# Causal masks as products on TensorE for all key tiles, and the low halves of the gated activations on GpSimd

## The chip, the cores and the metric

The kernel runs on one core of one Trainium2 chip. The metric is device time of one execution in microseconds (us). Before the change three runs took 2172.05, 2172.14 and 2174.50 us; the median is 2172.14 us.

## The reference, cut to what matters

The input x has 2 sequences of 1024 tokens with 1024 features. One layer norm feeds two branches, and their product is added to x:

```python
xn = layernorm(x)
s = attention(xn, wq, wk, wv, wo)        # 32 heads of 32, 8 key/value heads, rotary, causal softmax
g = silu(ffn(xn, 4-bit weights))         # gate/up to 2752, h = silu(gate) * up, then down to 1024
out = x + s * g
```

The causal mask adds minus infinity to every score whose key lies after its query, ahead of the softmax. The feed-forward weights are stored as 4-bit numbers with a scale and a zero for each group, and are rebuilt on the chip.

## The kernel before, in words

Every product of the kernel is made of float16 or bfloat16 pairs: a float32 value is split into a high half (the value rounded) and a low half (the value minus its rounding), and three matmuls, high by high, high by low and low by high, make one product. So whatever feeds TensorE needs two steps after the arithmetic: a copy that rounds (on ScalarE) and a subtraction (on VectorE or GpSimd).

The program has three parts. `project_qkv` normalises x and makes queries, keys and values (up to about 288 us). `attend_and_expand` does two things side by side: the attention of 2 x 32 = 64 heads, and the gate and up products of the feed-forward, cut in 22 tiles of 128 hidden features times 4 blocks of 512 tokens, which makes 88 units. `finish` projects the attention's result and makes the down product; a part of its preparation (sums of quarters of the down weights, "items", in `scalar_tail`, `vector_tail` and `gpsimd_tail`) is done within the later steps of the middle part.

The middle part is a list of 90 steps, written out by hand for every engine. Step k holds head k (while there is one, k < 64) and unit k (k < 88). Each step has 8 slots; slot i holds key tile t = ORDER[i] of the head, in the order 7, 0, 6, 1, 5, 2, 4, 3. In a slot TensorE makes the scores of that key tile for all queries from t * 128 on (line 1076), a pair of row maxima products for a later head (line 1052), the products of the probabilities of the previous head with the values (lines 1099 to 1103) and six matmuls of the unit (line 1136: slots 0 to 3 gate, 4 to 7 up). Scores have two PSUM banks, so a score chunk waits until ScalarE has taken the chunk two before it (`exp_done`). ScalarE makes the exponentials into `probs` (line 1188), and between them the unit's Silu (line 1219, in slot 4, with a table load before and after it) and its high half (line 1229, in slot 2 of the next step). VectorE takes the maxima (lines 1275 and 1278), multiplies gate and up into `h` (line 1351) and rebuilds weights (lines 1293 to 1322). GpSimd makes the low halves of the probabilities (line 1430, `low`, one for each key tile), those of the rebuilt weights (lines 1401 and 1406, `pool_low`, followed by indirect DMAs that gather the next scales), and some of the items (lines 2114 and 2118).

The block of 128 keys by 128 queries on the diagonal has to be masked for each key tile. For the last four tiles in ORDER (5, 2, 4, 3) TensorE adds the mask into the PSUM bank: a second matmul with `maskb` as the weights and `ident` as the moving operand, 128 columns (line 1079). For the first four (7, 0, 6, 1, the list `ZEROED`) the scores are left unmasked, and GpSimd sets the 128 x 128 block of the exponentials to zero with an affine_select (line 1425), waits for its own instruction (`causal`) and then subtracts.

The unit's low half is formed on VectorE (line 1360, `hidden`, in slot 4 of the next step). It signals `hlo_done`. Two queues wait for that: SyncE stores both halves (`store_hidden`, waits through the helper of line 79, issues at line 950) ahead of everything else in its step but the shifts that feed the next maxima; and ScalarE's Silu two units later, which writes the same buffer of `h`.

Of the kernel before, what the change touches and what calls it, by code (L numbers as in the profile page):

```python
# [8 lines left out]
ALU = mybir.AluOpType  # L9
# [9 lines left out]
P = 128  # L19
# [3 lines left out]
ST = S // P  # L23
# [40 lines left out]
def at(m, u, off, unroll=2):  # L64

    k = u + off
    return m + k // unroll, k % unroll


def inside(m, u, n, unroll=2):  # L70

    return not isinstance(m, int) or 0 <= unroll * m + u < n
# [34 lines left out]
def tile_width(j):  # L107

    return FLAST if isinstance(j, int) and j == FTILES - 1 else P
# [660 lines left out]
def attend_and_expand(nc, ctx, small, last_high, drained, q_d, k_d, v_d, o_d, ident, maskb, qT, kT, qk_loaded, vn, v_loaded, probs, p_lo, o, o_stored,  # L770
# [6 lines left out]
    R = 2 * REP  # L777
    NU = TC * FTILES
    M = NU // R
    ORDER = [7, 0, 6, 1, 5, 2, 4, 3]  # L780
    SC = [(t, max(c, t * P), c + BANK) for t in ORDER for c in range(t * P // BANK * BANK, S, BANK)]
    NC = len(SC)
# [4 lines left out]
    MX_BANKS = 3  # L787
    WIDE = ST - 1
    START = {t: sum(S - k * P for k in ORDER[:i]) - t * P for i, t in enumerate(ORDER)}
    ZEROED = ORDER[:ST // 2]  # L790
    HELD = (NH // R + 1) * R
    AHEAD = [(j, half) for j in range(1, 6) for half in range(2)]
    AHEAD = dict(zip([(0, 1)] + AHEAD + [(6, 0), (8, 0), (8, 1), (9, 0)], range(NM + 3)))
    with ExitStack() as mem:
        def sb(name, shape, dt):
            return mem.enter_context(nc.sbuf_tensor(name, shape, dt))

        def sem(name):
            return ctx.enter_context(nc.semaphore(name))
# [7 lines left out]
        h = sb("h", [P, 2, BANK], F32)  # L807
        hT = sb("hT", [P, 2, 2, BANK], F16)
# [14 lines left out]
        shift_loaded = [sem(f"shift_loaded{i}") for i in range(2)]  # L823
        sc_ready = sem("sc_ready")
        exp_done = sem("exp_done")
        causal = sem("causal")
        lo_done = sem("lo_done")
        p_used = sem("p_used")
        o_copied = sem("o_copied")
# [10 lines left out]
        hhi_done = sem("hhi_done")  # L840
        hlo_done = sem("hlo_done")
# [4 lines left out]
        def head(m, r):  # L846
            return R * m + r

        def exists(m, r):
            return inside(m, r, NH, R)  # L850
# [4 lines left out]
        def unit(m, r):  # L855

            if not inside(m, r, NU, R):
                return None
            return 2 * m + r // TC, r // TC % 2, r % TC
# [34 lines left out]
        def chunks_to(t):  # L894

            return max(i + 1 for i, c in enumerate(SC) if c[0] == t)

        def steps(step):

            for k in range(NU + 2):  # L900
                step(*at(0, 0, k, R))

        def count(m, r):
            return R * m + r
# [155 lines left out]
        def tensor(pe):  # L1060
            def scores(m, r, i):
                if not exists(m, r):
                    return
                hd, u, q = head(m, r), r // REP, r % REP
                if i == 0 and r == 0 and isinstance(m, int) and m == 0:
                    pe.wait_ge(ones_set, 1)
                if i == 0 and r % 2 == 0:
                    pe.wait_ge(shift_loaded[r // 2 % 2], 64 * ((R // 4) * m + r // 4 + 1))
                for n, (t, c, e) in enumerate(SC):
                    if t != ORDER[i]:  # L1070
                        continue
                    if not isinstance(m, int) or NC * hd + n >= SC_BANKS:
                        pe.wait_ge(exp_done, NC * hd + n + 1 - SC_BANKS)
                    bank = sc_ps[n % SC_BANKS]
                    added = c == t * P and t not in ZEROED
                    last = pe.matmul(bank[:, 0:e - c], kT[0:STACK + 1, u, t * P:(t + 1) * P],  # L1076
                                     qT[0:STACK + 1, u, q, c:e], start=True, stop=not added)
                    if added:
                        last = pe.matmul(bank[:, 0:P], maskb[:, BANK - P:BANK], ident[:, :], start=False, stop=True)  # L1079
                    last.then_inc(sc_ready, 1)  # L1080
# [258 lines left out]
        def vector(dve, tail):  # L1339
            def gated(m, r):  # L1340
                if not unit(m, r):
                    return
                j, _, t = unit(m, r)
                wt, e, q = tile_width(j), count(m, r), r % 2
                if wt == P:
                    dve.wait_ge(up_ready, e + 1)
                    up = up_ps[:, :]
                else:
                    up = (up_ps if t % 2 else gate_ps)[wt:2 * wt, :]
                dve.wait_ge(silu_done, e + 1)  # L1350
                dve.scalar_tensor_tensor(h[0:wt, q, :], up, H_SCALE / W_SCALE, h[0:wt, q, :], ALU.mult, ALU.mult  # L1351
                                         ).then_inc(h_done, 1)

            def hidden(m, r):
                if not unit(m, r):
                    return
                j, _, t = unit(m, r)
                wt, e, q = tile_width(j), count(m, r), r % 2
                dve.wait_ge(hhi_done, e + 1)
                dve.tensor_tensor(hT[0:wt, q, 1, :], h[0:wt, q, :], hT[0:wt, q, 0, :], ALU.subtract  # L1360
                                   ).then_inc(hlo_done, 1)

            def wo_low(m, r):

                if not isinstance(m, int) or not 0 <= R * m + r - (HELD - 2) < KT:
                    return
                s = R * m + r - (HELD - 2)
                dve.wait_ge(whi_done, s + 1)
                dve.scalar_tensor_tensor(w[:, 1, s, :], w_in[:, s % WO_STAGE, :], W_SCALE, w[:, 0, s, :],
                                         ALU.mult, ALU.subtract).then_inc(wlo_done, 1)  # L1370

            def step(m, r):
                for i in range(ST):
                    if maxima_at(m, r, i):
                        dve_maxima(dve, *maxima_at(m, r, i))
                    if i == 0:
                        gated(*at(m, r, -1, R))
                    if i == 4:
                        hidden(*at(m, r, -1, R))
                    for slot, kind, n, j, u, number in rounds(m, r):  # L1380
                        if i == slot - 2:
                            dve_nibbles(dve, kind, n, j, number)
                        if i == slot:
                            dve_rebuild(dve, kind, n, j, u, number)
                    if i in (2, 6):
                        tail(dve, R * m + r, i // 4 + 1)
                if count(m, r) == 0:
                    drained(dve)
                    for q in range(REP):
                        last = dve.memset(o[:, :, 0, q * VW + VH:(q + 1) * VW], 0.0)  # L1390
                    last.then_inc(zeros_set, 1)
                wo_low(m, r)
                tail(dve, R * m + r, 0)

            steps(step)
# [20 lines left out]
        def gpsimd(pool, tail):  # L1416
            def low(m, r, n):
                if not exists(m, r):
                    return
                t = ORDER[n]  # L1420
                if t in ZEROED:
                    first = [k for k, c in enumerate(SC) if c[0] == t][0]
                    pool.wait_ge(exp_done, NC * head(m, r) + first + 1)
                    block = probs[:, r % 2, START[t] + t * P:START[t] + (t + 1) * P]
                    pool.affine_select(out=block, in_=block, pattern=[[1, P]], compare_op=ALU.is_ge, fill=0.0, base=0,
                                       channel_multiplier=-1).then_inc(causal, 1)
                    pool.wait_ge(causal, len(ZEROED) * head(m, r) + n + 1)
                pool.wait_ge(exp_done, NC * head(m, r) + chunks_to(t))
                c = slice(START[t] + t * P, START[t] + S)
                pool.tensor_tensor(p_lo[:, r % 2, c], probs[:, r % 2, c], p_hi[:, r % 2, c], ALU.subtract  # L1430
                                   ).then_inc(lo_done, 1)

            def lows(m, r, at_slot):
                for slot, kind, n, j, u, number in rounds(m, r):
                    if slot == at_slot:
                        pool_low(pool, kind, n, j, u, number)

            def step(m, r):
                low(m, r, 0)
                low(m, r, 1)  # L1440
                lows(*at(m, r, -1, R), 7)
                tail(pool, R * m + r, 1)
                low(m, r, 2)
                low(m, r, 3)
                tail(pool, R * m + r, 2)
                low(m, r, 4)
                low(m, r, 5)
                lows(m, r, 3)
                tail(pool, R * m + r, 3)
                low(m, r, 6)  # L1450
                low(m, r, 7)
                tail(pool, R * m + r, 4)

            steps(step)
# [882 lines left out]
```

## Time and profile before

| | us |
|---|---|
| median of three runs | 2172.14 |
| the profiled execution | 2170.03 |
| its span | 2168.3 |
| PE busy | 2139.3 |
| POOL busy | 1469.4 |
| DVE busy | 1523.9 |
| ACT busy | 947.8 |

PE is TensorE, PEld its weight loads, DVE VectorE, ACT ScalarE, POOL GpSimd, SP SyncE. The span goes from the first to the last instruction; the profiled execution is longer by what lies around it. Busy time counts an engine's own instructions, not its waits. A PE instruction's length runs to the modelled end of its pipeline, so that two neighbours overlap, and the pace of PE is read from one start to the next. The heads run from 288 to about 1360 us, the units alone from there to 1589 us; then `finish` has TensorE to itself.

### The profile page before, as it was taken

How to read it: one execution, taken by the hardware profiler on the slowest of the kernel's cores; microseconds unless marked ns; L12 is line 12 of the kernel's file. 1: busy time of each engine (PE TensorE's matmuls, PEld its weight loads, DVE VectorE, ACT ScalarE, POOL GpSimd, SP SyncE). 2: the span in 40 equal slices, each digit the busy share in tenths (PEclk: the TensorE clock that was granted, in tenths of full speed). 3: DMA queues.
4: the chain of work that ended last, by engine and by line, in shares of the span. 5: the costliest groups of instructions: out<-in, count | busy, mean ns of one | idle time of the engine just before them, and what ended most of it. 6: DMA issues, size and time to landing. Idle time of an engine off the chain costs nothing.

```text
span 2168.3 us, 38927 instructions
## 1 busy us (share of the span) xinstructions
PE 2139.3 (99%) x14848; PEld 1090.6 (50%) x14848; DVE 1523.9 (70%) x2544; ACT 947.8 (44%) x1646; POOL 1469.4 (68%) x1355
## 2 busy tenths in 40 slices
PE   7999999999999999999999999999999999999998
PEld 4555545555555555555555555444444444444443
DVE  5656768877788778877777873489868856565564
ACT  4433146666666666666666666233222221212111
POOL 4857699999999999999999999577600012323332
PEclk9999999999999999999999999999999999999999
DMA  6345223454455543555435544667569783333332
GB/s 208 107 101 128 59 64 84 92 95 89 98 104 103 100 83 90 113 103 99 74 97 105 110 74 93 136 186 217 144 203 323 248 294 113 111 112 111 112 122 87
DMA packets 295770, 270.58 MB, mean 125 GB/s; under 512 B 196540, under 2 KB 252342, under 8 KB 292512
## 3 DMA queue, kind: packets, MB, share of 16 engines
q1 hardware_dynamic: 283680, 225.81, 40.6%
q0 software_dynamic: 11904, 42.28, 7.5%
q8 instruction: 117, 1.92, 0.4%
q14 instruction: 69, 0.57, 0.1%
HBM read 177.09 MB, written 91.13 MB: 124 GB/s over the span
## 4 chain that ended last, share of the span: by engine, by line
PE 89%; DVE 4%; issue 3%; POOL 2%; DMA 2%; ACT 1%; SPq 0%; DVEq 0%; POOLq 0%; ACTq 0%
PE gu_ps L1136 33%; PE qk_ps L714 10%; PE out_ps L1779 10%; PE out_ps L1759 8%; PE sc_ps L1076 6%; PE mx_ps L1052 6%; PE dn_ps L1768 5%; PE dn_ps L1779 4%; PE o_ps L1099 4%; PE o_ps L1103 2%; PE v_ps L697 2%; DMA room<-down_scratch 1%; PE sc_ps L1079 1%; PE dn_ps L1771 1%; PE tr_ps L683 1%
## 5 line engine op out<-in xcount | busy, mean ns | idle before, releaser
L1136 PE MATMUL gu_ps<-xT,wg 128*128 128x512 f16 x4128 | 974.5, 378 | 3.4 <-DVE h L1351 3.4
L1430 POOL TENSOR_TENSOR room<-room 128x128 f16<-128x128 f32 (+7 forms) x512 | 618.8, 1225 | 26.9 <-ACT room L1188 4.6
L1136 PEld LDWEIGHTS gu_ps<-xT,wg 128*128 128x128 f16 x4128 | 368.6, 97 | 386.1 <-DVE h L1351 4.7
L1188 ACT ACTIVATE room<-sc_ps 128x512 f32<-128x512 f32 (+3 forms) x768 | 349.1, 489 | 399.3 <-PE sc_ps L1076 267.9
L2126 POOL TENSOR_TENSOR xT<-arena,xT 128x1024 f16<-128x1024 f32 x40 | 85.1, 2128 | 416.4 <-ACT xT L1894 416.4
L1076 PE MATMUL sc_ps<-arena 97*128 97x512 f16 (+3 forms) x768 | 217.8, 328 | 5.4 <-ACT room L1188 5.2
L1278 DVE TENSOR_REDUCE part<-mx_ps 128x1 f32<-128x512 f32 x256 | 164.4, 683 | 70.8 <-PE mx_ps L1052 70.8
L714 PE MATMUL qk_ps<-xT,w 128*128 128x512 f16 x960 | 212.5, 379 | 0.0
L139 POOL DMA_INDIRECT stock<-table_scratch,rows x176 | 177.6, 1009 | 40.0 <-issue 30.4
L1275 DVE CUSTOM_DVE_ANT_0 mx_ps<-mx_ps,maskb 128x128 f32<-128x128 f32 (+3 forms) x256 | 121.2, 514 | 101.4 <-PE mx_ps L1052 101.4
L1099 PE MATMUL o_ps<-arena,room 128*128 128x65 f16 x2240 | 191.2, 191 | 0.0
L1052 PE MATMUL mx_ps<-arena 96*128 96x512 f16 (+3 forms) x768 | 188.5, 325 | 0.6 <-DVE part L1278 0.5
L1103 PE MATMUL o_ps<-arena,room 128*128 128x33 f16 x2304 | 184.2, 178 | 0.0
L1099 PEld LDWEIGHTS o_ps<-arena,room 128*128 128x128 bf16 x2240 | 160.7, 97 | 23.6
L1103 PEld LDWEIGHTS o_ps<-arena,room 128*128 128x128 f16 x2304 | 148.7, 96 | 35.3
L1759 PE MATMUL out_ps<-room,arena 128*128 128x512 f16 x768 | 165.9, 379 | 0.0
L1275 DVE CUSTOM_DVE_ANT_0 mx_ps<-mx_ps,maskb,part 128x512 f32<-128x512 f32 (+3 forms) x256 | 131.7, 556 | 47.9 <-PE mx_ps L1052 47.6
L714 PEld LDWEIGHTS qk_ps<-xT,w 128*128 128x128 f16 x960 | 93.4, 98 | 108.0 <-issue 0.3
L1894 ACT ACTIVATE xT<-arena 128x1024 f16<-128x1024 f32 x40 | 42.3, 1057 | 226.5 <-DVE arena L2027 222.9
L1076 PEld LDWEIGHTS sc_ps<-arena 97*128 97x128 f16 x768 | 75.2, 98 | 101.9 <-ACT room L1188 32.7
L1759 PEld LDWEIGHTS out_ps<-room,arena 128*128 128x128 f16 x768 | 75.1, 98 | 90.6
L1401 POOL TENSOR_TENSOR wg<-wf,wg 128x512 f16<-128x512 f32 (+1 forms) x65 | 91.2, 1403 | 23.8 <-ACT wg L1164 23.7
(160 smaller groups left out, 3278.3 us busy)
## 6 DMA issues: line engine op xcount, KB each, us to landing
hidden_scratch<-hT SPq DMA_DIRECT2D x84, 256.0 KB, 3.2
o_scratch<-room SPq DMA_DIRECT2D x64, 260.0 KB, 9.5
room<-o_scratch SPq DMA_DIRECT2D x16, 1040.0 KB, 7.4
hT_in<-hidden_scratch SPq DMA_DIRECT2D x11, 1344.0 KB, 7.3
arena<-q_scratch SPq DMA_DIRECT2D x48, 256.0 KB
stock<-in_qw_d SPq DMA_DIRECT2D x42, 256.0 KB
down_scratch<-wd SPq DMA_DIRECT2D x42, 256.0 KB, 4.4
xin<-in_x SPq DMA_DIRECT2D x16, 512.0 KB, 4.3
```

The lines of the kernel that those rows point to most:

```text
L139: pool.indirect_dma_start(own[:, i, 0:row_width(j)], None, tab_gu, bass.IndirectOffsetOnAxis(ap=rows[:, i:i + 1], axis=0), element_offset= ...
L714: last = pe.matmul(qk_ps[bank_of(e)][:, :], w[:, wp, s, j * P:(j + 1) * P], xT[:, xp, s, tc * BANK:(tc + 1) * BANK], start=(s == 0 and k = ...
L1052: pe.matmul(mx_ps[n % MX_BANKS][:, 0:end - first], qT[0:STACK, u, q + e, t * P:(t + 1) * P], kT[0:STACK, u, first:end], start=True, stop=T ...
L1076: last = pe.matmul(bank[:, 0:e - c], kT[0:STACK + 1, u, t * P:(t + 1) * P], qT[0:STACK + 1, u, q, c:e], start=True, stop=not added)
L1099: pe.matmul(o_ps[:, c:c + VW], hi, vn[:, u, k, :], start=first, stop=False)
L1103: last = pe.matmul(o_ps[:, c:c + VH], lo, vn[:, u, k, 0:VH], start=False, stop=final)
L1136: last = pe.matmul(to[:, :], wg[:, u, wp, s, cols], xT[:, xp, s, tokens], start=(s == 0 and k == 0), stop=(s == KT - 1 and k == 2))
L1188: act.activation(probs[:, r % 2, START[t] + c:START[t] + e], sc_ps[n % SC_BANKS][:, 0:e - c], ACT.Exp, scale=float(1.0 / np.sqrt(HD))).the ...
L1275: dve.tensor_tensor_reduce(found, found, maskb[:, BANK - width:BANK], -1.0, least, ALU.add, ALU.min, shift[:, p, e, t:t + 1]).then_inc(mx_ ...
L1430: pool.tensor_tensor(p_lo[:, r % 2, c], probs[:, r % 2, c], p_hi[:, r % 2, c], ALU.subtract).then_inc(lo_done, 1)
L1759: last = pe.matmul(out_ps[u][:, cols], aT[:, u, xp, s, :], w[:, wp, s, cols], start=(s == 0 and k == 0), stop=(s == KT - 1 and k == 2))
L1779: last = pe.matmul(to, stationary(hp, i), blocks[kind][:, wp, i, :], start=(first and i == 0 and k == 0), stop=(final and i == PAIRS - 1 a ...
```

## The change

All eight key tiles get their diagonal mask on TensorE: the list `ZEROED` goes, and with it GpSimd's affine_select, the semaphore `causal` and its two waits. The function `hidden` goes from VectorE's slot 4 to GpSimd's queue, behind the first two `low` and the down weights' low half of the step and ahead of `tail` 1 and the third `low`. It computes the same, waits for the same `hhi_done` and signals the same `hlo_done`.

```diff
-    ZEROED = ORDER[:ST // 2]
...
-        causal = sem("causal")
...
-                    added = c == t * P and t not in ZEROED
+                    added = c == t * P
...
-            def hidden(m, r):
...
-                    if i == 4:
-                        hidden(*at(m, r, -1, R))
...
                 t = ORDER[n]
-                if t in ZEROED:
-                    first = [k for k, c in enumerate(SC) if c[0] == t][0]
-                    pool.wait_ge(exp_done, NC * head(m, r) + first + 1)
-                    block = probs[:, r % 2, START[t] + t * P:START[t] + (t + 1) * P]
-                    pool.affine_select(out=block, in_=block, pattern=[[1, P]], compare_op=ALU.is_ge, fill=0.0, base=0,
-                                       channel_multiplier=-1).then_inc(causal, 1)
-                    pool.wait_ge(causal, len(ZEROED) * head(m, r) + n + 1)
                 pool.wait_ge(exp_done, NC * head(m, r) + chunks_to(t))
...
+            def hidden(m, r):
+                if not unit(m, r):
+                    return
+                j, _, t = unit(m, r)
+                wt, e, q = tile_width(j), count(m, r), r % 2
+                pool.wait_ge(hhi_done, e + 1)
+                pool.tensor_tensor(hT[0:wt, q, 1, :], h[0:wt, q, :], hT[0:wt, q, 0, :], ALU.subtract
+                                   ).then_inc(hlo_done, 1)
...
                 low(m, r, 0)
                 low(m, r, 1)
                 lows(*at(m, r, -1, R), 7)
+                hidden(*at(m, r, -1, R))
                 tail(pool, R * m + r, 1)
                 low(m, r, 2)
                 low(m, r, 3)
```

## Rows read from the trace of the kernel before

**Rows 1.** The page, engines over the span, and TensorE's granted clock by slice.
```profile
PE 2139.3 (99%) x14848; PEld 1090.6 (50%) x14848; DVE 1523.9 (70%) x2544; ACT 947.8 (44%) x1646; POOL 1469.4 (68%) x1355
...
PEclk9999999999999999999999999999999999999999
```

**Rows 2.** Waits of the whole span: total us, times, longest us.
```profile
PE sc_ps L1076 <- ACT room L1188: 5.2, 5, 2.5
...
PE gu_ps L1136 <- DVE h L1351: 3.4, 2, 1.8
...
PE mx_ps L1052 <- DVE part L1278: 0.5, 2, 0.2
```

**Rows 3.** Waits from 400 to 1300 us, the one of GpSimd for ScalarE.
```profile
POOL room L1430 <- ACT room L1188: 2.2, 4, 0.6
```

**Rows 4.** Stretches: length, then busy PE, PEld, DVE, ACT, POOL, PEclk, DMA.
```profile
900.00:1000.00 100.00, 99.97 (x895) 54.14 (x894) 72.69 (x162) 61.35 (x117) 94.61 (x98) 1.00 0.40 89
1400.00:1500.00 100.00, 98.17 (x456) 44.30 (x455) 84.44 (x83) 32.69 (x51) 73.18 (x59) 1.00 0.67 197
1500.00:1600.00 100.00, 98.46 (x457) 44.48 (x456) 77.95 (x93) 28.58 (x48) 54.38 (x42) 1.00 0.53 155
```

**Rows 5.** PE in order of time, 700 to 705 us: start, length, instruction, count.
```profile
700.53 1.46 PE L1136 MATMUL gu_ps<-xT,wg 128*128 128x512 f16 x6
702.00 0.39 PE L1076 MATMUL sc_ps<-arena 97*128 97x512 f16 x1
702.22 0.22 PE L1079 MATMUL sc_ps<-ident,maskb 128*128 128x128 f16 x1
702.28 0.38 PE L1052 MATMUL mx_ps<-arena 96*128 96x256 f16 x2
...
702.73 1.45 PE L1136 MATMUL gu_ps<-xT,wg 128*128 128x512 f16 x6
704.02 0.22 PE L1076 MATMUL sc_ps<-arena 97*128 97x128 f16 x1
704.08 0.22 PE L1079 MATMUL sc_ps<-ident,maskb 128*128 128x128 f16 x1
704.14 0.38 PE L1076 MATMUL sc_ps<-arena 97*128 97x512 f16 x1
```

**Rows 6.** Groups by line and shape: busy us, mean ns, idle before.
```profile
L1425 POOL TENSOR_SCALAR_AFFINE_SELECT room<-room 128x128 f32<-128x128 f32 x256 | 101.9, 398 | 0.4
...
L1360 DVE TENSOR_TENSOR hT<-h,hT 128x512 f16<-128x512 f32 x84 | 75.2, 895 | 5.8 <-ACT hT L1229 5.8
...
L1430 POOL TENSOR_TENSOR room<-room 128x512 f16<-128x512 f32 x64 | 67.4, 1053 | 1.0
...
L1406 POOL TENSOR_TENSOR wd<-stock,wd 128x512 f16<-128x512 f32 x42 | 63.8, 1520 | 4.5 <-ACT wd L1170 4.5
...
L1079 PE MATMUL sc_ps<-ident,maskb 128*128 128x128 f16 x256 | 56.3, 220 | 0.0
...
L1079 PEld LDWEIGHTS sc_ps<-ident,maskb 128*128 128x128 bf16 x256 | 25.3, 99 | 23.1
```

**Rows 7.** POOL in order of time, 713 to 714.5 us.
```profile
713.51 0.75 POOL L1430 TENSOR_TENSOR room<-room 128x128 f16<-128x128 f32 x1
```

**Rows 8.** PE in order of time, 724.5 to 726.3 us.
```profile
725.12 0.19 PE L1099 MATMUL o_ps<-arena,room 128*128 128x65 f16 x1
```

**Rows 9.** ACT in order of time, 697 to 703 us.
```profile
701.56 0.87 ACT L1188 ACTIVATE room<-sc_ps 128x256 f32<-128x256 f32 x2
```

**Rows 10.** DVE in order of time, 1475 to 1490 us.
```profile
1478.59 3.03 DVE L1360 TENSOR_TENSOR hT<-h,hT 128x512 f16<-128x512 f32 x1
```

**Rows 11.** POOL in order of time, 1475 to 1490 us.
```profile
1478.80 1.16 POOL L2114 TENSOR_TENSOR arena<-room 128x512 f16<-128x512 f16 x1
1479.91 1.16 POOL L1401 TENSOR_TENSOR wg<-wf,wg 128x512 f16<-128x512 f32 x1
```

**Rows 12.** Waits of SyncE's queue.
```profile
SPq L79 <- DVE hT L1360: 620.2, 88, 15.4
```

More of the change, by code:

```diff
@@ L1352, in gated @@
                                          ).then_inc(h_done, 1)
-            def hidden(m, r):
[L1355 to L1361, printed above, removed]
             def wo_low(m, r):
```

## The prediction

> **What bounds the kernel now.** I read the page's engine lines first. TensorE is busy 2139.3 of the span's 2168.3 us and its granted clock is at the full level, 2.4 GHz, in every slice [rows 1]. Since a PE length runs to a modelled end, a busy share alone proves little, so I went on to three other views. The waits: in the whole span PE sat idle for ScalarE's exponentials 5.2 us, for VectorE's `h` 3.4 us and for the maxima 0.5 us [rows 2]; there is no wait of PE for a low half of GpSimd. The stretches: PE is busy 99.97 of 100 us from 900 to 1000, 98.17 and 98.46 from 1400 to 1600, where GpSimd has fallen to 73.18 and 54.38 [rows 4]. The PE timeline: six gate or up matmuls followed by the next slot's scores take 1.29 us from 702.73 to 704.02, and 1.47 us from 700.53 to 702.00 [rows 5]. So PE issues back to back, except for a stall of 1.47 - 1.29 = 0.18 us ahead of the score chunk of key tile 4 (slot 6), which needs the bank that the exponentials started on ScalarE at 701.56 have to empty [rows 9]; those come behind the Silu and its table loads. The heads' stretch is therefore TensorE's.
>
> GpSimd is the other suspect there, with 94.61 of 100 us [rows 4]. But it isn't the pace. It waited for exponentials only 2.2 us from 400 to 1300 [rows 3], so it is behind ScalarE nearly always, yet far ahead of its reader: the first low half of the head after 706 us is started at 713.51 [rows 7], and the first product that reads it at 725.12 [rows 8]: written at 714.26, it lies there for 10.9 us.
>
> **The masks that come to TensorE.** Four key tiles of each of 64 heads get a second matmul: 256 more of line 1079, as many as there are [rows 6]. What one costs is the time by which the next start is put off: 702.22 to 702.28 and 704.08 to 704.14, 0.06 us each [rows 5]. Its mean length, 220 ns [rows 6], is no price, as the neighbours overlap with it. The new ones follow score chunks of 128, 512, 256 and 384 columns, and the four of today's list do too (tile 3, 4, 2 and 5), so the rows above stand for all of them: after the chunk of 512 columns as after the one of 128. Sum: 256 x 0.06 = 15.4 us. As starts are given to 0.01 us, the ends are 0.05 and 0.07, that is 12.8 and 17.9 us. All of it is on the path, for nothing but PE's own work stands before the next start.
>
> Its weights load in 99 ns [rows 6], longer than the 0.06 us of the chunk of 128 columns ahead of the mask at 704.08; no gap shows there, so the load is hidden. The Trainium skill ("TensorE: Matmul & The Clock Gate", section Back-to-back issue gap) has a stream of weight loads and matmuls of 128 columns sustain about 81 ns for each; by that the term would be an estimated 20.7 us. The trace doesn't agree, and the sum goes by its 0.06 us.
>
> **What GpSimd loses and gains.** 256 affine_selects go: 101.9 us, 398 ns each [rows 6]. 88 subtractions of 128 x 512 come. GpSimd does the same kind of subtraction in 1053 ns (line 1430) to 1520 ns (line 1406) [rows 6]. A step of the heads thus changes by 1.05 - 4 x 0.398 = -0.54 us to 1.52 - 1.59 = -0.07 us. This lies under TensorE, whose step grows by 4 x 0.06 = 0.24 us, so GpSimd gets more room, and I put it at nothing. The cover is the 10.9 us just read; were it gone, each us would count.
>
> The moved subtraction brings a wait for `hhi_done` into GpSimd's queue. Behind it stand items and the third `low`. ScalarE writes the high half right after the exponentials of slot 2, which the third `low` needs anyway, and GpSimd runs behind those [rows 3], so I expect no idle time from it in the heads' stretch. Those who wait for `hlo_done` are SyncE, which already spends 620.2 us waiting there, 7 us a step [rows 12], and the Silu two units on. Both get the signal at about the time they do now; either could get it 1.5 us sooner or later, against that 7 us. Cost nothing.
>
> VectorE is freed of 88 subtractions of 895 ns on average [rows 6], 79 us. In the heads' stretch it is busy 72.69 of 100 us [rows 4] and PE waited for its maxima 0.5 us [rows 2]: at most those 0.5 us come back.
>
> **The units without heads**, from 1360 to 1589 us, are the one place where VectorE matters: both waits of PE for `h` fall in 1400 to 1600 (3.4 us, longest 1.8) [rows 2, 4], and VectorE is busy 84.44 of 100 us there [rows 4]. Freed of 24 subtractions, it could end both: -3.4 us. On the other side, the two engines get in each other's way: the subtraction that VectorE started at 1478.59 took 3.03 us, to 1481.62 [rows 10], against 895 ns on average [rows 6], while GpSimd ran two subtractions from 1478.80 to 1481.07 [rows 11]. If each moved one holds VectorE up for as long as GpSimd has it, at most 1520 ns, and gives back 895 ns, that is 24 x 0.63 = 15 us at the most; as VectorE is idle 15.56 of 100 us there, a part of it is covered. -3.4 and +15 are the bounds. I take 0, because freed time and added hindrance are of one size: VectorE's 895 ns include its own share of such hindrance, and 1053 ns [rows 6] is the nearest row for what GpSimd adds.
>
> **Sum.** 15.4 + 0 = 15.4 us. The profiled execution took 2170.03 us (its span 2168.3 and 1.7 around it), so it becomes 2185.4. The median shown is 2172.14, 2.1 above it, so I predict 2172.14 + 15.4 = 2187.5 us.
>
> **Rivals.**
> - VectorE is locked out. With no short affine_select between them, GpSimd's subtractions stand back to back, and one more is put behind the units. Price: VectorE late for `h` in 24 units by up to 0.63 us each, and late for a maximum in the heads' stretch. For it: 3.03 us at 1478.59 [rows 10]. Against it: PE waited only 0.5 us for maxima with GpSimd at 94.61 [rows 2, 4], and the heads' stretch loses more GpSimd time than it gets. Half of the bound, 8 us, gives 2195.5 us, the whole of it 2202.5. The Trainium skill ("SBUF — State Buffer", section Who interferes with whom) has a VectorE instruction with two SBUF inputs and a GpSimd one that reads SBUF exclude each other, the second blocked until the first is done. By this rule, moving a subtraction to the slower engine lengthens the time that the pair is held; the trace agrees where 3.03 us end 0.55 us behind GpSimd's second.
> - Slack takes part of it. PE's waits for `h` and maxima end (3.9 us), and in the heads at both ends, where PE waits for exponentials (5.2 us in 5 waits) [rows 2], some 1 us of masks goes into those waits: 15.4 - 4.9 = 10.5, 2182.6 us. The repeated 0.18 us of slot 6 can't help: new masks stand in slots 0 to 3, and the stall is counted from the exponentials of slot 4.
> - Faster: GpSimd sets the pace and PE's busy lengths conceal it. Place: its queue in each of 64 heads; price -0.54 us each (above), 34.6 us, 2172.14 - 34.6 = 2137.5 us. It decides if PE's product with a low half starts as soon as that is written. For it: 94.61 of 100 us [rows 4]. Against it: the lead of 10.9 us [rows 7, 8] and PE starts that follow each other without gaps [rows 5].
>
> **How the numbers follow.** Forecast 0.72, VectorE locked out 0.14, slack 0.10, GpSimd as the pace 0.02, and 0.02 for a saving that nothing here names. The forecast's own ends are 2172.14 + 12.8 - 3.4 = 2181.5 and 2172.14 + 17.9 + 5 = 2195, with a third of the hindrance; the slack case lies inside, and half of the locked case just outside. I give 2182 to 2196 us. What can be told from no change here is 0.2%, 4.3 us: faster means under 2167.8, slower over 2176.5. Faster 0.03, the same 0.04 (slack case with larger waits ended), slower 0.93.
>
> **What would show it.** Line 1079 with 512 matmuls, each putting the next start off by 0.06 us; the start of the first `finish` product later by about 15 us, and the time from there to the end unchanged. GpSimd under 94 in 900 to 1000, without PE gaining. The step on the units shows in PE's waits for `h`: over 3.4 us means VectorE locked out, none means the slack case. The prediction is wrong if PE's starts behind a new mask are 0.1 us or more apart, if PE waits for maxima or low halves in the heads, or if the time falls, which would say that PE was waiting all along where these rows show it working.

## The result, and the profile after

The changed kernel takes 2308.53 us (median of four runs, 2306.86 to 2310.66). The kernel before, run beside it on the same chip, takes 2173.32 (2172.05 to 2175.32). The ratio is 1.0622 with a 95% interval of 1.0610 to 1.0635: 135.2 us slower, where 15.4 were forecast and the range ended at 2196.

The page of the kernel after: engines over the span (2308.5 us), and the granted clock by slice; they answer to [rows 1].

```profile
PE 2194.3 (95%) x15104; PEld 1118.0 (48%) x15104; DVE 1621.7 (70%) x2456; ACT 951.7 (41%) x1646; POOL 1446.6 (63%) x1187
...
PEclk9999999999999999999999999999999999999999
```

PE was idle 29.0 us of its span before (2168.3 - 2139.3) and is idle 114.2 us now (2308.5 - 2194.3). VectorE is busy *longer*, 1621.7 against 1523.9 us, with 88 instructions fewer. GpSimd is busy less. Where the time went, by the first start of a line's weights on PE (the two lines of one kernel come from two answers, each with first and last start):

Kernel before: products of the probabilities, then the first product of `finish`.

```profile
L1099 PEld LDWEIGHTS o_ps<-arena,room x2240: 96/97/100, 307.7 to 1366.2; 128*128 128x128 bf16 x187
...
L1759 PEld LDWEIGHTS out_ps<-room,arena x768: 97/98/98, 1588.6 to 1754.2; 128*128 128x128 f16 x192
```

Kernel after, the same two.

```profile
L1097 PEld LDWEIGHTS o_ps<-arena,room x2240: 96/97/152, 310.1 to 1493.4; 128*128 128x128 bf16 x187
...
L1749 PEld LDWEIGHTS out_ps<-room,arena x768: 97/98/98, 1728.8 to 1894.4; 128*128 128x128 f16 x192
```

The heads end at 1493.4 instead of 1366.2: 127.2 us. The units without heads take 235.4 instead of 222.4 us: 13.0. From the first product of `finish` to the end of the span it is 579.7 us in both. So nine tenths were lost in the heads' stretch, the place that the forecast held for safe. The waits of PE in the kernel after, whole span (total us, times, longest), answering to [rows 2]:

```profile
PE mx_ps L1050 <- DVE shift L1273: 75.5, 15, 5.0
...
PE gu_ps L1134 <- DVE h L1349: 6.4, 6, 3.0
PE sc_ps L1074 <- ACT room L1186: 5.1, 5, 2.4
PE gu_ps L1134 <- ACT h L1217: 3.5, 4, 1.5
PE gu_ps L1134 <- POOL wg L1388: 2.8, 3, 1.6
```

The wait for the maxima has grown from 0.5 us to 75.5, in 15 waits of 5 us. Twelve of them fall in the 900 us from 400 to 1300, one in 75 us, that is one in four steps of the heads. One such place follows, in three timelines. GpSimd first:

```profile
736.31 4.45 POOL L1410 TENSOR_TENSOR room<-room 128x512 f16<-128x512 f32 x4
740.73 1.15 POOL L1393 TENSOR_TENSOR wd<-stock,wd 128x512 f16<-128x512 f32 x1
742.03 0.96 POOL L147 DMA_INDIRECT stock<-table_down_scratch,rows  x1 [0.16 <-issue]
743.01 1.16 POOL L1424 TENSOR_TENSOR hT<-h,hT 128x512 f16<-128x512 f32 x1
744.12 3.02 POOL L1410 TENSOR_TENSOR room<-room 128x256 f16<-128x256 f32 x3
747.49 1.54 POOL L1410 TENSOR_TENSOR room<-room 128x768 f16<-128x768 f32 x1 [0.34 <-ACT room L1186]
```

VectorE in the same stretch:

```profile
737.72 4.31 DVE L1291 TENSOR_SCALAR stock<-stock 128x256 uint32<-128x256 uint32 x1
...
742.67 5.03 DVE L1311 TENSOR_TENSOR wf<-stock 128x512 f32<-128x512 uint8 x1
747.74 1.84 DVE L1320 SCALAR_TENSOR_TENSOR wf<-wf,stock 128x512 f32<-128x512 f32 x1
749.50 0.55 DVE L1273 CUSTOM_DVE_ANT_0 mx_ps<-mx_ps,maskb 128x384 f32<-128x384 f32 x1
749.98 0.14 DVE L1273 DVE_READ_ACCUMULATOR2_ANT shift<- 128x1 f16 x1
```

And PE:

```profile
744.75 0.38 PE L1050 MATMUL mx_ps<-arena 96*128 96x512 f16 x1
750.17 0.61 PE L1050 MATMUL mx_ps<-arena 96*128 96x512 f16 x1 [5.04 <-DVE shift L1273]
...
751.12 2.72 PE L1134 MATMUL gu_ps<-xT,wg 128*128 128x512 f16 x6
```

Read them together. GpSimd runs four low halves of the probabilities and one of the down weights without a break from 736.31 to 741.88. VectorE's instruction of 737.72 ends 0.15 us behind that. Then come the gather, the moved subtraction and three low halves, to 747.14; VectorE's instruction of 742.67 ends 0.56 us behind that, after 5.03 us. The same instruction at a like place of the kernel before (its mean there is 905 ns from 400 to 1300):

```profile
745.02 0.67 DVE L1313 TENSOR_TENSOR wf<-stock 128x512 f32<-128x512 uint8 x1
```

The maximum for which PE waits is queued behind these two, and is read out at 750.12, 0.05 us ahead of PE's next start.

A second loss stands behind each wait. Stretches of the kernel after: length, then busy PE, PEld, DVE, ACT, POOL, granted clock, DMA.

```profile
900.00:1000.00 100.00, 94.66 (x820) 51.07 (x821) 72.15 (x137) 53.36 (x101) 75.62 (x66) 0.94 0.39 74
1500.00:1600.00 100.00, 94.27 (x434) 41.75 (x433) 59.75 (x58) 26.60 (x42) 65.53 (x55) 1.00 0.72 165
744.90:750.10 5.20, 0.23 (x2) 0.00 (x0) 5.17 (x5) 2.97 (x5) 3.79 (x3) 0.83 0.62 167
750.20:754.20 4.00, 4.00 (x22) 1.80 (x23) 1.57 (x4) 0.04 (x1) 3.07 (x3) 0.50 0.13 41
755.00:759.00 4.00, 4.00 (x34) 2.06 (x31) 0.77 (x5) 1.19 (x5) 2.29 (x2) 0.97 0.04 17
```

PE stands idle for 5 us, and the granted clock falls; from 750.2 to 754.2 it is 0.50, the lower of its two levels, 1.2 GHz, though PE is at work all that time. Six matmuls take 2.72 us there and 1.46 at the upper level [rows 5]. From 755 to 759 it is 0.97: the lower level ends about 0.2 us into that stretch, at 755.2. By these rows an estimated 5.0 us of work, from 750.17 on, go at half speed, and lose 2.5. The forty slices of the page hide this: a 9 stands for 0.9 and more, and 900 to 1000 has 0.94.

The sum, an estimate from these rows: 75.5 for the waits (15 of about 5.03), 15 x 2.5 = 38 for the slow stretches, 14.7 for the masks (e3, below): 128, against 127.2 read. The answer to [rows 4]: in 900 to 1000 GpSimd falls from 94.61 to 75.62, as it now waits for exponentials that PE delivers late (129.6 us in 97 waits from 400 to 1300, against 2.2 in 4 [rows 3]), and VectorE is as busy as it was (72.15 against 72.69) with 137 instructions in place of 162.

### The profile page after: what moved, and what is told of

Same layout as the page of the kernel before. It is cut to its first block, busy times and chain, and to the rows that moved or that the text cites. A ratio compares the mean times of both kernels' runs of the same rounds, so it can differ in the third digit from the quotient of the medians.

```text
span 2308.5 us, 38927 instructions
## 1 busy us (share of the span) xinstructions
PE 2194.3 (95%) x15104; PEld 1118.0 (48%) x15104; DVE 1621.7 (70%) x2456; ACT 951.7 (41%) x1646; POOL 1446.6 (63%) x1187
## 3 DMA queue, kind: packets, MB, share of 16 engines
q1 hardware_dynamic: 283680, 225.81, 39.5%
## 4 chain that ended last, share of the span: by engine, by line
PE 82%; DVE 9%; issue 4%; POOL 3%; DMA 1%; ACT 1%; DVEq 0%; SPq 0%; POOLq 0%; ACTq 0%
PE gu_ps L1134 29%; PE qk_ps L714 9%; PE out_ps L1769 9%; PE out_ps L1749 7%; PE mx_ps L1050 5%; PE sc_ps L1074 5%; PE dn_ps L1758 4%; DVE wf L1311 4%; PE dn_ps L1769 4%; PE o_ps L1097 3%; PE v_ps L697 2%; PE o_ps L1101 2%; DVE wf L1320 1%; PE sc_ps L1077 1%; DVE mx_ps L1273 1%
## 5 line engine op out<-in xcount | busy, mean ns | idle before, releaser
L1134 PE MATMUL gu_ps<-xT,wg 128*128 128x512 f16 x4128 | 999.8, 385 | 12.8 <-DVE h L1349 6.4
L1410 POOL TENSOR_TENSOR room<-room 128x128 f16<-128x128 f32 (+7 forms) x512 | 602.6, 1199 | 172.0 <-ACT room L1186 170.6
L1050 PE MATMUL mx_ps<-arena 96*128 96x512 f16 (+3 forms) x768 | 197.4, 335 | 76.8 <-DVE shift L1273 75.5
L1074 PE MATMUL sc_ps<-arena 97*128 97x512 f16 (+3 forms) x768 | 229.2, 333 | 5.2 <-ACT room L1186 5.1
L139 POOL DMA_INDIRECT stock<-table_scratch,rows x176 | 182.8, 1038 | 40.0 <-issue 32.1
L1097 PE MATMUL o_ps<-arena,room 128*128 128x65 f16 x2240 | 196.2, 193 | 0.0
L1311 DVE TENSOR_TENSOR wf<-stock 128x512 f32<-128x512 uint8 (+1 forms) x65 | 180.2, 2772 | 0.4 <-issue 0.3
L1050 PEld LDWEIGHTS mx_ps<-arena 96*128 96x128 f16 x768 | 67.1, 100 | 118.3 <-DVE shift L1273 87.2
L1424 POOL TENSOR_TENSOR hT<-h,hT 128x512 f16<-128x512 f32 (+1 forms) x88 | 104.2, 1184 | 29.8 <-ACT hT L1227 29.0
## 6 DMA issues: line engine op xcount, KB each, us to landing
o_scratch<-room SPq DMA_DIRECT2D x64, 260.0 KB, 10.9
```

Of the source, the lines that this page charges most:

```text
L1050: pe.matmul(mx_ps[n % MX_BANKS][:, 0:end - first], qT[0:STACK, u, q + e, t * P:(t + 1) * P], kT[0:STACK, u, first:end], start=True, stop=T ...
L1097: pe.matmul(o_ps[:, c:c + VW], hi, vn[:, u, k, :], start=first, stop=False)
L1134: last = pe.matmul(to[:, :], wg[:, u, wp, s, cols], xT[:, xp, s, tokens], start=(s == 0 and k == 0), stop=(s == KT - 1 and k == 2))
L1311: dve.tensor_tensor(left.rearrange("p b (h f) -> p b h f", h=2), of_n, zero.rearrange("p b (h f) -> p b h f", h=2), ALU.subtract).then_inc ...
```

## The experiments

Three theories stood at first. **A**: it was the zeroings, with their waits, that let VectorE in between GpSimd's subtractions, and without them VectorE is locked out for a whole run of them. **B**: the subtraction moved to GpSimd is what locks VectorE out. **C**: 256 masks more cost PE itself far more than 0.06 us each. The kernel before takes 2169.06 us beside the first four runs and 2168.98 beside the other four; in the table each is against its own.

| kernel | median us | ratio, 95% | us more |
|---|---|---|---|
| e1 masks only | 2237.34 | 1.0312 (1.0295 to 1.0329) | 68.3 |
| e2 moved subtraction only | 2208.53 | 1.0182 (1.0165 to 1.0199) | 39.5 |
| e3 masks, zeroing kept | 2183.78 | 1.0068 (1.0051 to 1.0085) | 14.7 |
| e4 after, with self-waits | 2194.29 | 1.0116 (1.0099 to 1.0133) | 25.2 |
| f1 masks only, with self-waits | 2184.39 | 1.0066 (1.0049 to 1.0083) | 15.4 |
| f2 after, one self-wait in a head | 2214.44 | 1.0206 (1.0189 to 1.0223) | 45.5 |
| f4 e4, late units on VectorE | 2183.94 | 1.0068 (1.0051 to 1.0085) | 15.0 |
| b1 before, six tiles zeroed | 2216.05 | 1.0221 (1.0203 to 1.0239) | 47.1 |

**e3: the masks by themselves.** The kernel before, with all eight masks made on TensorE and the zeroing of the four blocks left in place beside them.

```diff
-                    added = c == t * P and t not in ZEROED
+                    added = c == t * P
```

> The kernel before with all eight masks on TensorE, and the four affine_selects kept although their blocks are zero already: the masks' own cost. Theories A and B: 256 x 0.06 = 15 us more, 2186 to 2192 us, no long waits. Theory C: 2280 us or more.

Measured: 14.7 us more, 57 ns for each of 256 masks. No wait of PE for maxima is left in its trace, and the granted clock stays at the upper level. C falls: the masks cost what the forecast said. They alone can't make 135.

**e1: masks without the zeroing, the subtraction left on VectorE.**

```diff
-    ZEROED = ORDER[:ST // 2]
+    ZEROED = []
```

> The kernel before with all eight masks on TensorE and no affine_select; the gated activations' low half stays on VectorE. Theory A (the affine_selects were the places where VectorE got between GpSimd's subtractions; without them GpSimd's subtractions of the heads run on one behind the other and hold VectorE up for over 4 us): still slow, 2280 to 2320 us, with PE waiting some 5 us for a maximum every fourth step. Theory B (the subtraction moved to GpSimd is what holds VectorE up): near 2173 + 15 = 2188 us. Theory C (a mask product costs TensorE far more than 0.06 us): about 2300 us, but without long waits of PE for maxima.

Measured: 68.3 us more, 53.6 above e3. The only difference to e3 is that GpSimd's zeroings and their waits are gone. GpSimd has less to do, and the kernel gets slower. PE's waits in e1, and one stretch with its clock (length, busy PE, PEld, DVE, ACT, POOL, granted clock, DMA):

```profile
PE mx_ps L1052 <- DVE shift L1275: 29.1, 15, 2.0
...
900.00:1000.00 100.00, 97.91 (x857) 52.83 (x856) 79.27 (x152) 59.53 (x112) 77.31 (x67) 0.98 0.53 96
```

The clock falls here too, behind 13 of the 15 waits: after the wait that ends at 725.26 it is 0.50 from 725.9 to 729.3, while PE works. An estimate of the sum: 14.7 for the masks, 29.1 for the waits, 13 x 1.7 = 22 for 3.4 us at half speed each, 66 of 68.3.

That bears A out in kind, though it came out below the figures of A (2280 to 2320 us, waits of some 5 us). The remaining 67 us between e1 and the kernel after (135.2 - 68.3) come with the moved subtraction. Some 13 of them stand in the units without heads (222.1 us in e1, 235.4 after; see f4). In the heads it lengthens the run, so that VectorE's longest instruction from 400 to 1300 us grows from 3.81 us in e1 to 5.03, and the wait from 2.0 us to 5.0. So B has a part, on top of A.

**e2: the moved subtraction alone, with the four zeroings kept.** The function `hidden` goes to GpSimd as in the change; `ZEROED` and the masks stay as before.

> The kernel before with the gated activations' low half on GpSimd, and nothing else: four masks stay affine_selects. Theory A: no long lock, VectorE's waits stay under 3 us; GpSimd has 1.05 to 1.5 us more in a step of 16.7 us where it had about 5% left, so 2173 to 2230 us, whatever it goes over. Theory B: slow as the changed kernel, 2290 us or more, with PE waiting 5 us for maxima. Theory C: 2173 us.

Measured: 39.5 us more, within the range of A. In the heads this is not the same mechanism. Waits of e2, PE's first, then VectorE's from 400 to 1300 us:

```profile
PE mx_ps L1052 <- DVE part L1278: 21.0, 14, 1.6
PE gu_ps L1136 <- DVE h L1351: 7.3, 6, 3.0
PE gu_ps L1136 <- POOL wg L1390: 5.6, 4, 4.2
...
DVE stock L1319 <- DMA stock<-table_down_scratch,rows: 40.7, 13, 3.3
```

VectorE waits 40.7 us for the gathers of scales (0.7 us in the kernel before). GpSimd issues those gathers, and it is full: 853.37 of the 900 us from 400 to 1300, against 850.22 in the kernel before, and no wait for ScalarE is left in its queue there. With one more subtraction in a step the heads take 28 us longer (they end at 1394.4 instead of 1366.2): it had no room for it. The units without heads add 9 us (231.4 against 222.4), as in f4 below. So the four zeroings were a load and a cure at once: with them and the subtraction GpSimd is late, without them VectorE is locked out.

**e4: the changed kernel with a break put back.** In `low`, ahead of the first four low halves of a head, GpSimd waits for its own previous low half. Nothing is computed differently; the wait is for something that is just finishing on the same engine.

```diff
+                if n < ST // 2 and ST * head(m, r) + n > 0:
+                    pool.wait_ge(lo_done, ST * head(m, r) + n)
```

> The changed kernel with one wait added ahead of the first four low halves of each head: GpSimd waits until its own subtraction before has ended, where the affine_selects stood. Theory A, if an empty place in GpSimd's queue is enough to let VectorE in: 2185 to 2200 us, VectorE's subtraction of the zeros (2772 ns on average in the changed kernel) back under 1500 ns. Theory A, if it was the short instruction itself: 2290 to 2310. Theories B and C: 2290 to 2310 us.

Measured: 25.2 us more instead of 135.2. Four empty waits in a head give back 110 us. PE waits no more for maxima, and the granted clock stays at the upper level. The groups of VectorE by line, 400 to 1300 us (busy, mean ns, idle before): the kernel after,

```profile
L1311 DVE TENSOR_TENSOR wf<-stock 128x512 f32<-128x512 uint8 x36 | 121.4, 3373 | 0.3 <-issue 0.3
L1291 DVE TENSOR_SCALAR stock<-stock 128x256 uint32<-128x256 uint32 x24 | 71.1, 2961 | 0.0
```

and e4:

```profile
L1311 DVE TENSOR_TENSOR wf<-stock 128x512 f32<-128x512 uint8 x40 | 66.4, 1661 | 0.3 <-issue 0.3
...
L1291 DVE TENSOR_SCALAR stock<-stock 128x256 uint32<-128x256 uint32 x26 | 46.8, 1801 | 0.0
```

The same instruction takes 3373 ns on average in the one and 1661 in the other (2772 and 1535 over the whole span, where under 1500 was expected). This is the run that settles it: it is neither the zeroing's work nor the masks, but the break in GpSimd's run. A count over both traces from 400 to 1300 us says the same. I took each VectorE instruction that ran at least 0.15 us over its usual shortest length, and looked at each end of a GpSimd instruction within it: did VectorE finish one usual length later (let in), or was it passed over? Where GpSimd stood idle for 0.06 us or more at that end, VectorE was let in every time: 25 of 25 before, 97 of 97 after, 67 of 67 in e4. Where GpSimd went straight on, it was let in at 141 of 176 places before (all 49 in front of a zeroing among them), and at 71 of 191 after. Which of those places let it in I can't tell from the records.

**f1: the same breaks in e1**, so that neither the moved subtraction nor the lock-out is left.

> All masks on TensorE, the gated low half on VectorE as before, and GpSimd waiting for its own subtraction before ahead of the first four low halves of a head. Theory A (an empty place in GpSimd's queue lets VectorE in): the 53 us that masks alone cost beyond their products are gone, 2181 to 2188 us, PE at 99.9 of 100 us in the heads. Theory B (the moved subtraction is a cause of its own in the heads' stretch, and the waits healed that): no prediction that differs here. If the waits had helped only by slowing GpSimd into another phase with VectorE: anything from 2190 to 2240.

Measured: 15.4 us more (2184.39 us), as e3 within the intervals, and below the 2190 to 2240 that another phase of GpSimd would have given. The masks' price is all that stays, now without the zeroings: the break was all that they gave VectorE.

**f2: one break in a head** in place of four in the kernel after, ahead of the fourth low half (`if n == 3`).

> The changed kernel with one wait in a head, ahead of the fourth low half, so that the run of moved subtraction, third, fourth and fifth low half breaks behind the third. Theory A: the subtraction of the zeros that took 5.03 us gets in 2.5 to 3 us sooner, PE's waits of 5.0 us every fourth step shrink to 2 to 2.5, and with the clock that falls behind them each time some 60 us come back: 2230 to 2270 us. If only the whole set of waits helps: 2300.

Measured: 45.5 us more (2214.44 us), less than expected. Its waits, and its stretch from 900 to 1000:

```profile
PE mx_ps L1050 <- DVE shift L1273: 19.4, 15, 1.3
...
900.00:1000.00 100.00, 97.40 (x877) 53.16 (x876) 80.09 (x147) 60.68 (x114) 89.98 (x78) 1.00 0.45 102
```

There are still 15 waits, of 1.3 us instead of 5.0, and its granted clock is 1.00 from 900 to 1000: behind the short waits the clock didn't fall. Line 1291 is still held for up to 4.40 us from 400 to 1300, but line 1311 behind it for 2.63 at most, where the kernel after has 4.31 and 5.03 one behind the other. So one break nearly ends the second lock, the wait falls by 3.7 us in each of 15 places (56 us), and the slow stretches go with it (an estimated 38 us): 94, against 90 by which the heads end sooner (1403.0 instead of 1493.4).

**f4: e4 with the units from 64 on formed by VectorE**, as in the kernel before; the heads' stretch stays as in e4.

```diff
+            def hidden(m, r):
+                if not unit(m, r) or count(m, r) < NH:
+                    return
...
+                if e == NH:
+                    dve.wait_ge(hlo_done, NH)
```

> The kernel with the self waits (2194 us), but the low halves of the 24 units that run without heads are formed on VectorE as before. If those 24 subtractions on GpSimd cost the 10 us that it took over the masks alone (2184 us): 2182 to 2187 us and PE's waits for h at 2 to 4 us. If the 10 us lie in the heads' stretch: 2194.

Measured: 15.0 us more; at 2183.94 us it is 10.4 below e4. PE's waits in e4 and in f4 tell where they are. e4:

```profile
PE gu_ps L1134 <- DVE h L1349: 7.3, 6, 3.0
...
PE gu_ps L1134 <- POOL wg L1388: 2.0, 3, 0.9
PE gu_ps L1134 <- ACT h L1217: 2.0, 3, 1.3
```

f4:

```profile
PE gu_ps L1134 <- DVE h L1349: 3.2, 2, 1.9
```

11.3 us of waits in the units fall to 3.2. So the moved subtraction costs about 10 us in the units without heads, apart from anything in the heads, and nothing in the heads once the breaks are there. What makes these 10 us isn't shown. VectorE held up by GpSimd is one candidate. Another is the subtraction's own wait: in these units of the kernel after GpSimd stands 16.5 us waiting for the high half (7 waits, up to 4.2), and VectorE waits 15.1 us for GpSimd's items behind it, against 4.9 before.

**b1: the other direction.** The kernel before with six tiles zeroed by GpSimd and two masks left on TensorE (`ZEROED = ORDER[:6]`). If GpSimd had room, this would save 128 masks.

> The kernel before, the other way round: six key tiles zeroed on GpSimd and two masked on TensorE. TensorE saves 128 x 0.058 us = 7.4 us. If GpSimd has room for two more affine_selects in a step (0.96 us): 2160 to 2165 us. If it has none, as with the moved subtraction (1.2 us more a step, 39 us slower): 2170 to 2195.

Measured: 47.1 us more, 2216 us, above even the 2170 to 2195 given for no room. GpSimd has no time to spare, as in e2 (from 400 to 1300 us it waits only 7.2 us for ScalarE), and the gathers are late: VectorE waits 43.2 us for them there. One of these waits in b1:

```profile
561.11 0.14 DVE L1275 DVE_READ_ACCUMULATOR2_ANT shift<- 128x1 f16 x1
566.72 0.91 DVE L1319 TENSOR_TENSOR stock<-stock 128x512 f32<-128x512 uint32 x1 [5.47 <-DMA stock<-table_down_scratch,rows]
```

GpSimd issued that gather at 560.16, and the next instruction in VectorE's queue needs it; the maxima behind it made PE wait up to 3.9 us. The clock falls behind these waits as well (0.50 from 850 to 854). No kernel of these beats the one before: neither a subtraction more (e2) nor two zeroings more (b1) fit into GpSimd's step.

## Why the prediction was wrong

- *The heads' stretch is TensorE's.* Right of the kernel before; it held afterwards only as long as VectorE kept its time.
- *The masks, 256 x 0.06 = 15.4 us.* Right: 14.7 alone in e3, 15.4 in f1. In the kernel after line 1077 has 512 matmuls. The Trainium skill's 81 ns ("TensorE: Matmul & The Clock Gate", section Back-to-back issue gap), an estimated 20.7 us, is not what this stream of mixed widths shows; 57 ns is.
- *GpSimd's -0.54 to -0.07 us a step, put at nothing, with a lead of 10.9 us as the cover.* This is the step that failed, together with the one on VectorE two items below. It priced GpSimd's work by its sum. The sum fell indeed (1469.4 to 1446.6 us), and GpSimd's lead covered nothing that mattered, for the loss lay in who is let in between its instructions. The 398 ns of a zeroing and its waits were counted as a cost alone, while they were VectorE's door: without them the heads lose 53.6 us beyond the masks (e1), and with the moved subtraction on top the kernel loses 135.2; with bare waits in their place the loss of e1 is gone (f1).
- *The wait for `hlo_done` and the new wait in GpSimd's queue cost nothing.* Nothing in the runs points at them in the heads: e4 and f4 agree there, and from 400 to 1300 us GpSimd waits only 6.7 us for the high half in the kernel after. In the units they may have a part of the 10 us (f4); that stays open.
- *VectorE freed of 79 us; "at most those 0.5 us come back".* Wrong in sign: VectorE's busy time rose by 97.8 us, and PE's wait for maxima by 75, with an estimated 38 us of slow clock behind it.
- *The units, -3.4 to +15, taken as 0.* The bounds held, the choice didn't: +13.0 read in the trace, and f4 gives back 10.4 of it. The end of the range that came from 24 x 0.63 us was the nearer one, but that it came about by VectorE being held up, as that sum has it, isn't shown. PE's waits there name 12.7 us (6.4 + 3.5 + 2.8) against 3.4 before; of the 3.7 left over, one slow stretch of the clock from 1670 on (0.50 from 1670.3 to 1673.3) may make an estimated 1.7.
- *The rival "VectorE is locked out"* named the mechanism, with a chance of 0.14. But it put its price in the units and the whole of it at 15 us. The argument against it in the heads was that GpSimd loses more time there than it gets, and that PE waited only 0.5 us for maxima with GpSimd at 94.61. Both rows were read rightly. The first is a sum and says nothing of how long one run lasts; the second was true because of the zeroings that the change takes away. The same rows held the hint: VectorE's 3.03 us in [rows 10] lay across two subtractions of GpSimd that stand back to back [rows 11].
- The rule behind that rival, of "SBUF — State Buffer" in the Trainium skill, section Who interferes with whom, is that whoever comes first has the shared pair for its whole instruction, and the other blocks. The trace agrees on the lock and goes further: VectorE waited through four and more GpSimd instructions in a row (5.03 us at 742.67), not through one. The `tensor_scalar` of line 1291, with one input, was held for 4.31 us too; the same section counts that operation among those that can take both ports.
- *The clock* had no place in the forecast. An estimated 38 us of the loss are PE working at 1.2 GHz behind its waits.
- *The other two rivals.* GpSimd as the pace fell: f1 takes 100 us of zeroings off GpSimd, keeps a break, and is as slow as e3. Slack took little: in e3 PE's waits for `h` and for exponentials are 7.2 us (2.1 + 5.1) against 8.6.

What would have corrected it blind: for each engine that the change takes small instructions from, ask what ran in the gaps that they made. In the order of GpSimd's queue after the change, four low halves and the down weights' stand one behind the other, and the moved one with three more; the trace after has these runs at 4.45 + 1.15 us and 1.16 + 3.02. A VectorE instruction that starts with such a run can end with it. The slack that the maxima had shows only in the runs: where VectorE's longest instruction from 400 to 1300 us took 3.06 us (the kernel before) PE waited 0.5 us, and where it took 3.81 (e1) 29.1. It is no scale, as it matters which instruction stands ahead of the maximum: f2 has one of 4.40, and PE waited 19.4.

## What to carry to other kernels

Where VectorE and GpSimd both work from SBUF, look at the longest unbroken run of GpSimd instructions, not at its busy share: taking short instructions or waits out of that run can cost far more than they took. A wait of GpSimd for its own previous instruction lets VectorE in (2308.5 to 2194.3 us here), and in f1 it cost next to nothing: 15.4 us more than before, where the masks alone make 14.7. Before moving work to an engine that is 95% busy, look at what else it issues: here its late gathers held VectorE up for 40.7 us (e2).

## What the runs showed of the hardware

- VectorE, once it waits for GpSimd, is not always let in at the end of the GpSimd instruction that it waits for. With GpSimd idle for 0.06 us or more it got in each time (97 of 97 after); with GpSimd going straight on, at 71 of 191 ends. One instruction of 0.67 us took up to 5.03.
- TensorE's granted clock fell to 0.50 behind idle waits of 5.0 us, and PE worked an estimated 5.0 us at 1.2 GHz before it was back. Behind waits of 2.0 us it fell at 13 of 15 places (e1); behind waits of 1.3 us (f2) the stretch from 900 to 1000 kept 1.00.
- A mask of 128 columns between score chunks costs 57 ns of TensorE's time (14.7 us for 256), though each lasts 220 ns and its weights load in 99.
